# The scores of the second attention in 32x32 tiles of TensorE's array, transposed by VectorE straight out of PSUM

### Which function is being tuned?

```python
HEADS, D_K = 32, 16
q, k, v = (proj(w_q), proj(w_k), proj(w_v))          # B x 32 heads x 32 tokens x 16
scores = jnp.einsum('bhqd,bhkd->bhqk', q, k) / jnp.sqrt(jnp.float32(D_K))
attn = jax.nn.softmax(scores, axis=-1)
out = jnp.einsum('bhqk,bhkd->bhqd', attn, v)
```

### What does the change do?

The scores of a unit are made in one go: 64 matmuls with 32 rows, 32 columns of weights (one sequence's keys of one pair of heads) and 64 columns of data (that sequence's queries of both parities). The four sequences of a tile go to the four quarters of the output partitions, so that only wanted blocks are computed. Units alternate between two halves of the banks. The pairs 0 and 1 come first, the pairs 2 and 3 second, and VectorE transposes each half straight from PSUM to `sc2`. ScalarE's copies and `sT2` are gone, the value products read the probabilities in another order, and in a unit VectorE does the first half's softmax start before it copies out the values of the unit before.

```diff
@@ scores2 and values2, TensorE
-            def scores2(u, q):
+            def scores2(u):
...
-                if u or q:
-                    pe.wait_ge(s2_evac, u * 8 + q * 4)
+                if u > 1:
+                    pe.wait_ge(s2_evac, (u - 1) * 2)
                 else:
                     pe.wait_ge(o_ok, STEPS * 4)
-                for t in range(TILES):
-                    for r in range(GROUP):
-                        ins = nc.tensor.matmul(att[:, r, tile(t)], k2_f[quarter(r), tile(t)],
-                                               q2_f[quarter(r), q, tile(t)], start=True, stop=True)
-                ins.then_inc(s2_full, 1)
+                for h in range(2):
+                    for t in range(TILES):
+                        at = u % 2 * TILES * 2 * T + t * 2 * T
+                        for r in (2 * h, 2 * h + 1):
+                            for b in range(4):
+                                mine = slice(t * P + b * T, t * P + b * T + T)
+                                ins = nc.tensor.matmul(att[quarter(b), r, at:at + 2 * T], k2_f[quarter(r), mine],
+                                                       q2_f[quarter(r), :, mine], start=True, stop=True)
+                    ins.then_inc(s2_full, 1)
...
+                p = pT2[:, :, :, :].rearrange("p h (r a q) t -> p a q (h r) t", r=2, a=TILES)
...
-                                                   pT2[quarter(b), q, t * GROUP:(t + 1) * GROUP, :],
-                                                   start=q == 0, stop=q == 1)
+                                                   p[quarter(b), t, q, :, :], start=q == 0, stop=q == 1)
@@ unit, TensorE
-                scores2(u, 0)
+                scores2(u)
...
                     values2(u - 1)
-                scores2(u, 1)
@@ ScalarE
-            def scores_out2(u, q):
-                act.wait_ge(s2_full, u * 2 + q + 1)
-                if u or q:
-                    act.wait_ge(sT2_free, u * 2 + q)
-                for r in range(4):
-                    src = att[quarter(r), :, :].rearrange("p g (a t) -> p a g t", a=TILES)
-                    copy(sT2[quarter(r), :, :].rearrange("p (a g) t -> p a g t", a=TILES), src[:, :, :, quarter(r)])\
-                        .then_inc(s2_evac, 1)
...
-                scores_out2(u, 0)
...
-                scores_out2(u, 1)
...
+                exponent(soft2(u, 1), half(sc2, 1), HD2 ** -0.5)
                 if c > 1 and hb == 1:
                     hidden2(1, c - 2)
                 if c and hb == 2:
                     hidden2(0, c - 1)
-                exponent(soft2(u, 1), half(sc2, 1), HD2 ** -0.5)
@@ VectorE
-            def softmax_first2(u, q):
-
-                dve.wait_ge(s2_evac, u * 8 + q * 4 + 4)
-                nc.vector.transpose(half(sc2, q), sT2[:, :, :]).then_inc(sT2_free, 1)
-                dve.wait_ge(sT2_free, u * 2 + q + 1)
-                less_largest(half(sc2, q))
+            def softmax_first2(u, h):
+
+                dve.wait_ge(s2_full, u * 2 + h + 1)
+                at = u % 2 * TILES * 2 * T
+                src = att[:, 2 * h:2 * h + 2, at:at + TILES * 2 * T].rearrange("p r (n t) -> p r n t", t=T)
+                nc.vector.transpose(half(sc2, h).rearrange("p (r n) t -> p r n t", r=2), src).then_inc(s2_evac, 1)
+                dve.wait_ge(s2_evac, u * 2 + h + 1)
+                less_largest(half(sc2, h))
@@ unit, VectorE
+                softmax_first2(u, 0)
                 if u:
                     attention_out2(u - 1)
-                softmax_first2(u, 0)
+                softmax_first2(u, 1)
...
-                softmax_first2(u, 1)
```

More of the change, by code:

```diff
@@ L265, in build @@
             q2_f = sb("q2_f", [P, 2, CT], of=second)
-            sT2 = sb("sT2", [P, TILES * GROUP, T], of=second)
             o2_f = sb("o2_f", [P, CT], of=second)
@@ L298, in build @@
         pv_full, o_hi_ok, o_ok = sems("pv_full o_hi_ok o_ok")
-        s2_full, s2_evac, sT2_free = sems("s2_full s2_evac sT2_free")
+        s2_full, s2_evac = sems("s2_full s2_evac")
         zeroed, o2_act, o2_dve, o2_hi_ok, o2_ok = sems("zeroed o2_act o2_dve o2_hi_ok o2_ok")
```

### What does the profiler show before the change?

The page is one execution under the profiler, slowest core; times in us unless marked ns, Lnnn a source line. Parts: engine busy times, 40 slices in busy tenths (PEclk is TensorE's granted clock), DMA queues, the critical chain, the costliest instruction groups (busy, mean ns, idle before and its releaser), DMA issues.

```text
span 1854.4 us, 27612 instructions
## 1 busy us (share of the span) xinstructions
PE 1745.0 (94%) x10656; PEld 1429.6 (77%) x10656; DVE 1258.9 (68%) x1854; ACT 808.3 (44%) x1400; POOL 1011.0 (55%) x726
## 2 busy tenths in 40 slices
PE   6789999999999999999999999999987988989887
PEld 4568888878888887888888788888775777777765
DVE  3797767677776767677676767777666667565632
ACT  4335444443444444344434434444455565454531
POOL 6546655665666566565656656565534544436340
PEclk9889999999999999999999999999998999999989
DMA  5223332333333233333323333332233222233311
GB/s 174 64 63 91 90 96 77 89 102 95 91 90 96 75 90 100 98 91 89 95 73 94 92 105 91 85 96 74 80 97 102 79 69 74 67 119 88 106 43 46
DMA packets 77746, 163.98 MB, mean 88 GB/s; under 512 B 8880, under 2 KB 9136, under 8 KB 76720
## 3 DMA queue, kind: packets, MB, share of 16 engines
q1 hardware_dynamic: 77616, 162.21, 29.4%
HBM read 153.78 MB, written 8.39 MB: 87 GB/s over the span
## 4 chain that ended last, share of the span: by engine, by line
PE 77%; DVE 11%; ACT 3%; POOL 3%; issue 3%; DMA 2%; POOLq 0%; DVEq 0%; SPq 0%; ACTq 0%
PE ring L433 23%; PE ring L434 22%; PE ring L435 22%; PE att L505 2%; POOL w_lo L1375 2%; PE att L433 2%; PE att L435 2%; PE att L434 2%; ACT sT L724 1%; PE ring L470 1%; DMA raw<-in_stream 1%; DVE sc L1135 1%; PE att L569 1%; DVE sc L1118 1%; PE ring L580 1%
## 5 line engine op out<-in xcount | busy, mean ns | idle before, releaser
L1375 POOL TENSOR_TENSOR w_lo<-raw,w_hi 128x512 fp32r<-128x512 f32 (+1 forms) x472 | 697.7, 1493 | 362.0 <-ACT w_hi L724 361.7
L433 PE MATMUL ring<-act_hi,w_hi 128*128 128x512 f32 x1200 | 478.8, 399 | 25.7 <-POOL w_lo L1375 17.1
L434 PE MATMUL ring<-act_hi,w_lo 128*128 128x512 f32 x1200 | 471.9, 393 | 0.0
L435 PE MATMUL ring<-act_lo,w_hi 128*128 128x512 f32 x1200 | 471.3, 393 | 0.0
L724 ACT ACTIVATE w_hi<-raw 128x512 fp32r<-128x512 f32 (+1 forms) x472 | 309.0, 677 | 93.2 <-DMA raw<-in_stream 49.4
L1375 POOL TENSOR_TENSOR q_lo<-roping,q_hi 128x512 fp32r<-128x512 f32 x128 | 166.2, 1298 | 242.9 <-ACT q_hi L724 242.9
L433 PEld LDWEIGHTS ring<-act_hi,w_hi 128*128 128x128 f32 x1200 | 228.3, 190 | 78.1 <-issue 17.3
L433 PE MATMUL ring<-o_hi,w_hi 128*128 128x512 f32 x704 | 278.0, 395 | 9.8 <-DVE o_lo L1089 8.1
L434 PE MATMUL ring<-o_hi,w_lo 128*128 128x512 f32 x704 | 275.7, 392 | 0.0
L435 PE MATMUL ring<-o_lo,w_hi 128*128 128x512 f32 x704 | 275.7, 392 | 0.0
L724 ACT ACTIVATE q_hi<-roping 128x512 fp32r<-128x512 f32 x128 | 81.0, 633 | 425.3 <-DVE roping L1084 425.3
(11 more groups left out here) (113 smaller groups left out, 2266.2 us busy)
## 6 DMA issues: line engine op xcount, KB each, us to landing
raw<-in_stream SPq DMA_DIRECT2D x232, 320.0 KB, 2.9
raw<-in_stream SPq DMA_DIRECT2D x240, 256.0 KB, 2.6
raw<-in_xT SPq DMA_DIRECT2D x16, 256.0 KB, 2.9
y_T<-y_acc SPq DMA_DIRECT2D x4, 1024.0 KB, 4.8
raw<-y_T SPq DMA_DIRECT2D x16, 256.0 KB, 3.2
x<-in_xT SPq DMA_DIRECT2D x16, 256.0 KB, 3.7
out_T<-x SPq DMA_DIRECT2D x3, 1024.0 KB, 5.0
out_T<-x SPq DMA_DIRECT2D x4, 256.0 KB, 2.2
```

Source lines behind the costliest of these rows:

```text
L433: nc.tensor.matmul(out, w[0], x[0], start=start, stop=False)
L434: nc.tensor.matmul(out, w[1], x[0], start=False, stop=False)
L435: return nc.tensor.matmul(out, w[0], x[1], start=False, stop=stop)
L1375: return nc.gpsimd.tensor_tensor(out, whole, f(hi), ALU.subtract)
```

### What were the times without the change?

| what | before |
|---|---|
| median of the runs | 1856.25 us |
| the profiled execution | 1856.18 us, its span 1854.4 us |
| TensorE busy | 1745.0 us (94%), weight loads 1429.6 us |
| VectorE busy | 1258.9 us (68%) |
| ScalarE busy | 808.3 us (44%) |
| GpSimd busy | 1011.0 us (55%) |
| TensorE's share of the chain that ended last | 77%, VectorE's 11% |
| score matmuls of the second attention (line 569), 1345 to 1754 us | 1024 records of 32 rows x 128 columns |
| maximum of the scores on VectorE (line 1117), 33 in the second phase | 0.69 us each |

### What did the forecast say?

The prediction took TensorE's waits for copies out of the banks as the bound, with VectorE's chain pacing the first chunk. Wins of 10 and 5.5 us less losses of 7 and 2.5 gave 6 us faster: 1850 us, range 1836 to 1878.

### Did it help?

The edit cost 0.67% of the run time.

The changed kernel takes 1868.52 us (median of 4 runs, 1867.09 to 1869.45) against 1855.64 us for the kernel before, measured beside it: a ratio of 1.0067 with a 95% interval of 1.005 to 1.0085. It is slower by some 12.9 us.

The account below looks back on a forecast made before the run.

Parts of the forecast that it names:

- the wait for ScalarE's copies would go, and a bare wait for the value banks would come: Second attention, TensorE: 27.2 us of waits ahead of the second scores go; VectorE's value-bank copies (1.42 us) stand uncovered.
- VectorE's new order would cost after a routing: Units after a routing: VectorE's copies come 2.4 us later, less 1.2 us or more of scores; about 1.3 us lost.
- Five units after a routing: Second attention, units following a routing: together lose 7 us.
- five quiet ones: Second attention, five quiet units: 6.1 us up to the turn against some 5.6 us, together losing 2.5 us.
- the scores would take 2.5 us a unit: Second attention's scores: 128 matmul records a unit at some 20 ns, 2.5 us against 2.3 us.
- units 7 and 11, at the chunks' ends, would win 5.5 us: Where reloading activations holds ScalarE, the turn waits for two copies, not four and a score block: some 3 us won.
- units 1 to 3 would win 10 us: First chunk of the second attention: VectorE's chain sets the pace and sheds its stalls on ScalarE, winning 10 us.
- The named way to slower: Small matmuls keep 1.17 us for 32 records, scores take 4.7 us a unit: 1885 us; slower overall had chance 0.32.

### Why was the prediction wrong?

The main cause of the measured outcome is TensorE's clock. The change leaves TensorE with a bare wait at the head of every unit, ahead of the turn of the values. The second half of the scores used to run while ScalarE and VectorE emptied the value banks; now TensorE stands for 1.8 to 2.2 us in a quiet unit (one that follows no routing) and 3 to 7 us after a routing, and in 13 of the first 15 units, against 7 before, its clock drops to half, mostly for the projections that follow. The waits are longer than those they replaced, but the cheaper scores make up for that: from the scores to the turn, units 1 to 14 (counted from 0) take 107.1 us in sum before and 106.9 us after. From the turn to the next scores they take 265.5 us before and 279.6 us after, of which 14 us ran at half clock before and 49 us after.

The number that shows it: with four matmuls of the whole array added in the idle time, whose results nobody reads, the kernel took 1856.37 us instead of 1868.52 us, level with the 1856.48 us of the kernel before beside it, and the mean clock rose from 0.973 to 0.982, though the turns came no earlier. A second repair agrees: with only half of the scores put back behind the value products the kernel took 1855.71 us.

The forecast was 6 us faster, 1850 us; step by step:

- That the wait for ScalarE's copies would go, and a bare wait for the value banks would come: right. The bare wait was put at 1.6 us in a quiet unit and was 1.8 to 2.2 us.
- That VectorE's new order would cost after a routing: right in kind. With the copies alone put first again the kernel took 1859.49 us, so the order is worth 9.0 us by itself.
- What the waits do to the clock was missing from the sum, which took each wait at its own length. This is the step that failed, and it gave the outcome its sign: the stretches behind the turns grew by 14.1 us, more than the 12.9 us that the kernel lost. Five units after a routing were put at 7 us lost and lost 11.9; five quiet ones were put at 2.5 us lost, and four of them (4, 5, 9 and 13) alone lost 5.6. The trace of before had the warning in it, since the scores that follow a wait of 3.23 us there take 2.09 us instead of 1.17.
- That the scores would take 2.5 us a unit, at 20 ns a record, was too dear, and no row of before shows the 20 ns: they took 1.48 us, at 9.9 ns from start to start. The error was on the other side and hid about 1 us a unit; by the forecast's own sum the kernel would then have been faster still than 1850 us.
- That units 7 and 11, at the chunks' ends, would win 5.5 us was wrong: the timeline of before shows waits for ScalarE of only 0.93 and 1.84 us there, unlike the 6.29 us of unit 3, from which they were generalised. Unit 7 lost 1.2 us, unit 11 won 0.9, so 5.8 us of the forecast are missing here.
- That units 1 to 3 would win 10 us: right in sign, but units 0 to 3 together won 4.8 us. The time at half clock was the same there before and after (14 us), so the clock isn't why this win was over-sized. One reason that the trace shows: in unit 3 the turn now waits 6.0 us for ScalarE's copies of the values, where the second scores had waited 6.3 us for its other copies.
- The named way to slower, that the small matmuls would keep the old pace, didn't happen. The kernel got slower in a way that was not named.

What stays open: why the clock falls behind one wait and not behind another. Behind a wait of 1.8 to 1.9 us it fell in units 4, 7, 9, 11 and 13 of the changed kernel and not in unit 5; with VectorE's copies alone put first again it stayed full behind the same wait in units 4 and 11. Whether the small tiles have a part in it is open too. With the idle time filled by small-tile matmuls the kernel took 1884.59 us at a mean clock of 0.968, but TensorE also stood still ahead of these for 1.0 to 2.4 us in the quiet units where the clock fell, and it kept the clock in units 4, 5 and 9, where it stood for 0.4 to 0.7 us.

### What carries over to other kernels?

Before merging two blocks of work of an engine into one, look at what ran during the second: if it covered a copy that the next step needs, the copy becomes a bare wait as long as itself. A wait of TensorE can cost more than itself, because the matmuls after it may run at half clock: here a unit's start, waits and all, took as long as before, and the stretches behind the waits took 14 us more in sum. So read the granted clock behind the wait, unit by unit, and price it. Making a matmul block cheaper by small tiles didn't pay here, where its time was already covering something.

### What did the runs show of the hardware?

- Records on small tiles follow one another closely. 128 records of 32 x 32 weights and 64 columns took 1.47 us, the last of them some 0.21 us itself, so (1.47 - 0.21) / 127 = 9.9 ns from start to start. The Trainium skill, "TensorE: Matmul & The Clock Gate", section "Wait — 56ns, not 53.3ns?", puts the least distance of back-to-back matmuls at about 25 ns however small they are. These records, spread over eight tiles of the array in turn, come closer together than that, and the measurement decides.
- The granted clock can fall behind short waits, and not always. In quiet units of the changed kernel it fell to a mean of 0.72 over the 6 us behind a wait of 1.8 to 1.9 us (units 7, 9 and 13), and unit 5 kept the full clock behind the same wait. With whole-array matmuls in the wait of unit 7 it stayed at 1.00. With small-tile matmuls there it was 0.72 in unit 7, where TensorE had stood 1.28 us ahead of them, and 1.00 in unit 9, where it had stood 0.42 us.
- With more records in a row, TensorE shows more waits put down to issue. Waits put down to issue ahead of the value products grew from 1.0 us before to 4.1 us with the change and 8.1 us with the whole-array filler, and with the small-tile filler 12.7 us stood ahead of the filler itself. That TensorE's instructions had not yet arrived is only argued: packets of the instruction queue q8 went from 86 to 94 with the change, 95 with the whole-array filler and 109 with the small-tile one.
